# First attention: q projected transposed two groups ahead and regrouped through device memory, k and v projected for four and three heads at once

**Profile.** One profiled execution on the slowest core, in us unless ns is written; L12 is line 12 of the kernel. 1 busy time (PEld: TensorE's weight loads), 2 busy tenths in 40 slices (PEclk: granted clock), 3 DMA queues, 4 the chain that ended last, 5 costly groups with the idle time before them and its releaser, 6 DMA issues.

```text
span 341.4 us, 6827 instructions; the slowest of 8 cores (337.3 to 341.4 us)
## 1 busy us (share of the span) xinstructions
PE 326.4 (96%) x2189; PEld 265.5 (78%) x2189; DVE 235.6 (69%) x745; ACT 209.1 (61%) x547; POOL 166.6 (49%) x160
## 2 busy tenths in 40 slices
PE   8969999999999999999999999999999999989993
PEld 3749778796877869779687878887998867749992
DVE  2578888898888897888853125754176878634974
ACT  3266978889888897878874402573435888812430
POOL 0634147259577686837310331069855994401431
PEclk9989999999999999999999999998999999999987
DMA  7359511223102011110111100402153222000000
GB/s 181 111 164 273 182 43 37 76 60 81 59 24 62 21 34 62 31 58 18 39 58 33 33 0 0 156 0 101 40 187 121 61 67 61 2 2 0 4 0 31
DMA packets 10707, 21.96 MB, mean 64 GB/s; under 512 B 3632, under 2 KB 4272, under 8 KB 10288
## 3 DMA queue, kind: packets, MB, share of 16 engines
q1 hardware_dynamic: 10672, 21.53, 20.9%
HBM read 21.00 MB, written 0.52 MB: 63 GB/s over the span
## 4 chain that ended last, share of the span: by engine, by line
PE 76%; DVE 8%; POOL 7%; issue 6%; ACT 2%; POOLq 0%; DVEq 0%; ACTq 0%
PE bank L405 11%; PE bank L374 9%; PE bank L419 8%; PE bank L390 7%; PE bank L339 7%; PE bank L1003 6%; PE bank L1589 5%; POOL a_qk L765 3%; PE bank L362 3%; PE bank L1283 3%; PE bank L1270 3%; PE bank L136 2%; PE bank L1031 2%; PE bank L1305 2%; PE bank L1602 1%
## 5 line engine op out<-in xcount | busy, mean ns | idle before, releaser
L536 ACT ACTIVATE a_probs<-bank,a_nmax 128x256 f32<-128x256 f32 (+3 forms) x128 | 66.6, 531 | 13.3 <-DVE a_nmax L632 11.1
L632 DVE CUSTOM_DVE_ANT_0 bank<-bank,mask_rows 128x256 f32<-128x256 f32 (+3 forms) x128 | 60.6, 507 | 9.3 <-PE bank L374 8.9
L374 PE MATMUL bank<-a_k_t,a_q_t 128*128 128x256 f32 (+2 forms) x256 | 62.1, 351 | 2.4 <-ACT a_probs L536 1.2
L765 POOL TENSOR_TENSOR a_qk<-a_q_cos,a_q_sin 128x320 f32<-128x320 f32 x32 | 28.0, 876 | 48.1 <-DVE a_q_sin L624 48.1
L544 ACT COPY a_probs_t<-bank 128x512 f32<-128x512 f32 x64 | 36.6, 588 | 22.7 <-PE bank L390 21.5
L390 PE MATMUL bank<-ident,a_probs 128*128 128x128 f32 x320 | 47.5, 276 | 0.0
L374 PEld LDWEIGHTS bank<-a_k_t,a_q_t 128*128 128x128 f32 x256 | 38.6, 192 | 7.1 <-issue 4.9
L390 PEld LDWEIGHTS bank<-ident,a_probs 128*128 128x128 f32 x320 | 38.7, 142 | 4.8 <-ACT a_probs L536 1.2
L339 PE MATMUL bank<-a_w_qkv,x_t 128*128 128x384 f32 x192 | 40.0, 347 | 0.9 <-issue 0.9
L405 PE MATMUL bank<-a_probs_t,a_v 128*64 128x512 f32 (+3 forms) x256 | 38.0, 439 | 0.1
L339 PEld LDWEIGHTS bank<-a_w_qkv,x_t 128*128 128x128 f32 x192 | 32.8, 190 | 2.1 <-issue 1.1
(11 more groups left out here) (173 smaller groups left out, 632.0 us busy)
## 6 DMA issues: line engine op xcount, KB each, us to landing
a_spread<-a_by_row SPq DMA_DIRECT2D x16, 256.0 KB
a_w_raw<-in_w_qkv SPq DMA_DIRECT2D x8, 384.0 KB, 6.3
w_raw<-in_w_experts SPq DMA_DIRECT2D x5, 512.0 KB, 3.6
a_ug_raw<-in_w_ug SPq DMA_DIRECT2D x8, 256.0 KB, 8.6
a_w_out<-in_w_o SPq DMA_DIRECT2D x1, 2048.0 KB, 14.5
raw_room<-in_w_experts SPq DMA_DIRECT2D x4, 512.0 KB, 4.6
down<-in_w_dp SPq DMA_DIRECT2D x1, 1024.0 KB, 7.9
raw_room<-in_w_qk SPq DMA_DIRECT2D x1, 1024.0 KB, 6.0
```

The lines of the kernel that those rows point to most:

```text
L374: mm = pe.matmul(s_bank[c][:, col:col + wide], q_t[:, h, t * P:(t + 1) * P], k_t[m][:, 0:wide], start=(m == 0 and (t, col) == tiles[0]), s ...
L536: e = act.activation(probs[:, h % 2, PROB_AT[t]:PROB_AT[t] + w], s_bank[c][:, col:col + w], ACT.Exp, bias=nmax[:, h % 2, t:t + 1], scale=- ...
L632: m = dve.tensor_tensor_reduce(at, at, mask_rows[:, T - (t + 1) * P:], -1.0, -MASKED, ALU.add, ALU.min, nmax[:, h % 2, t:t + 1])
L765: pool.tensor_tensor(qk[:, t, 0:QK, :].rearrange("p h d -> p (h d)"), q_cos[:, t % 2, :], q_sin[:, t % 2, :], ALU.add)
```

**Timings so far.**

| what | value |
|---|---|
| time, median of 3 runs | 343.61 us (342.28 to 343.9) |
| profiled execution, its time and its span | 343.26 us, 341.4 us |
| TensorE busy | 326.4 us (96%) |
| VectorE, ScalarE, GpSimd busy | 235.6, 209.1, 166.6 us |
| TensorE's share of the chain that ended last | 76% |
| 110 to 130 us: TensorE, VectorE, ScalarE, GpSimd busy of 20 us | 19.72, 17.19, 16.89, 14.88 us |
| load of 1024 KB (w_dp), issue to landing | 7.9 us |
| DMA queues, share of 16 engines over the span | 20.9% |

**Reference program.**

```python
q = (x @ Wq).reshape(B, T, HQ, DH).transpose(0, 2, 1, 3)
kv = (x @ Wkv).reshape(B, T, 2, HK, DH)
k, v = kv[:, :, 0], kv[:, :, 1]          # each repeated for 4 query heads
q = q * cos + _rotate_half(q) * sin
k = k * cos + _rotate_half(k) * sin
scores = einsum('bhqd,bhkd->bhqk', q, k) * scale     # causal
attn = softmax(scores)
out = einsum('bhqk,bhkd->bhqd', attn, v)
x = _layernorm(x + out @ Wo)
# then a feed-forward layer, a second attention, a mixture of experts
```

**Modification.** q is projected transposed: the weights of 32 columns of each of four heads (first or second halves) are the stationary operand, all 512 positions move, and one bank holds one half of the rotation of four heads. VectorE multiplies by transposed tables of cos and sin, GpSimd sums, the result is stored to device memory (q_store) and read back, four reads of 32 partitions each, so that a head's 64 rows stand together twice. GpSimd rounds it and VectorE takes the rest. This is done two groups ahead. k and v of groups 1 to 4 are projected at once, those of 5 to 7 at once; k goes through k_store in the same way, one group read back at a time. Group 0 is still projected by rows and transposed. The transposes of q and k of groups 1 to 7 are gone; eight transposes turn the tables at the start. The spread of the reciprocals is now two transfers with 64 rows outermost instead of one with two. Some tiles share memory with others. The diff, cut to its core:

```diff
-            RAW, RING = 3, 2
-            w_raw = tmp("w_raw", [P, RAW, KC, COLS])
-            w_qkv = [tmp(f"w_qkv{n}", [P, RING, KC, COLS], F32R) for n in range(2)]
+            RAW, RING = 2, 2
+            HD = DH // 2
+            PER = P // HD
+            LATE = G0 - 1 - PER
+            w_raw = tmp("w_raw", [P, RAW, KC * HEADS, DH])
+            w_q = [tmp(f"w_q{n}", [P, RING, 2, KC * P], F32R) for n in range(2)]
             w_out = tmp("w_out", [P, HQ * DH // P, D])
-            rope = tmp("rope", [P, 2, TT, DH])
-            q_cos = tmp("q_cos", [P, 2, QK_COLS])
-            q_sin = tmp("q_sin", [P, 2, QK_COLS])
-            qk = tmp("qk", [P, TT, HEADS + 2, DH])
-            V_RING = 3
-            v = tmp("v", [P, V_RING, TT, DH])
+            cos_t, sin_t = tmp("cos_t", [P, T]), tmp("sin_t", [P, T])
+            q_rot = tmp("q_rot", [P, 4, T])
+            q_rows = tmp("q_rows", [P, HEADS, T])
+            v_start = tmp("v_start", [P, TT, DH])
+            v_late = tmp("v_late", [P, TT, LATE * DH])
...
+            q_store = nc.dram_tensor("a0_q_store", (2, HEADS, HD, T), F32, kind="Internal").ap()
+            k_store = [nc.dram_tensor(f"a0_k_store{n}", (2, PER, HD, T), F32, kind="Internal").ap() for n in range(2)]
...
+            K_AT, V_AT = (0, 2), (1, 3)
...
+                def store_q(g):
+                    sp.wait_ge(q_summed, 2 * g)
+                    after(sp, q_in, MOVES * (g - 1))
+                    sp.dma_start(q_store.rearrange("s h d t -> (h d) s t"), q_rot[:, 0:2, :]).then_inc(q_out, 16)
+                def place_q(g):
+                    sp.wait_ge(q_out, 16 * g)
+                    sp.wait_ge(*((q_t_ready, g * HEADS) if g > 1 else (qk_turned, 3)))
+                    for n in range(4):
+                        sp.dma_start(q_rows[n * HD:(n + 1) * HD], q_store[n % 2].rearrange("h d t -> d h t")).then_inc(q_in, 16)
+                def store_k(ph):
+                    sp.wait_ge(k_summed, 2 * (ph + 1))
+                    sp.dma_start(k_store[ph].rearrange("s g d t -> (g d) s t"), o_t[:, K_ROT_AT:K_ROT_AT + 2, :]).then_inc(k_out, 16)
+                def place_k(g):
+                    ph, j = divmod(g - 1, PER)
+                    sp.wait_ge(k_out, 16 * (ph + 1))
+                    sp.wait_ge(k_rounded, g)
+                    if g == 1:
+                        sp.wait_ge(x_t_ready, 1)
+                    if g == 3:
+                        sp.wait_ge(kv_split, 4)
+                    if g == PER + 1:
+                        sp.wait_ge(v_done, 4)
+                    for n in range(4):
+                        sp.dma_start(k_rows(g)[n * HD:(n + 1) * HD], k_store[ph][n % 2, j]).then_inc(k_in, 16)
...
-                    sp.dma_start(spread[:, n, :], by_row[n][0:2 * TT].rearrange("(h s) t j -> h (s t j)", h=2).rearrange(
-                        "h (o f) -> h o f", o=1).to_broadcast([2, DH, T])).then_inc(spread_in[n], 16)
+                    for h in range(2):
+                        row = by_row[n][h * TT:(h + 1) * TT].rearrange("(o s) t j -> o (s t j)", o=1)
+                        sp.dma_start(spread[h * DH:(h + 1) * DH, n, :], row.to_broadcast([DH, T])).then_inc(spread_in[n], 16)
...
+                store_k(0)
+                store_q(1)
+                place_k(1)
+                place_q(1)
+                sp.dma_start(x_all[:], x_rows).then_inc(rows_in, 16)
+                load_kv(1)
+                load_group(3)
...
-                    spread_rinv(i, 0)
-                    if RAW + 2 + i < G0:
-                        load_group(RAW + 2 + i)
-                    spread_rinv(i, 1)
+                    store_rows(i, 0)
+                    spread_rows(i, 0)
+                    if i == K_AT[1]:
+                        store_k(1)
+                    if i + 2 < G0:
+                        store_q(i + 2)
+                    if 0 < i < LAST:
+                        place_k(i + 1)
+                    if i + 4 < G0:
+                        load_group(i + 4)
+                    if i + 2 < G0:
+                        place_q(i + 2)
+                    store_rows(i, 1)
+                    spread_rows(i, 1)
+                    if i == 0:
+                        sp.dma_start(w_out[:], w_o0).then_inc(out_in, 16)
...
-                def turn_qk(i, n):
-
-                    pe.wait_ge(qk_ready, i * TT + TT)
-                    at = HEADS if n == 0 else 2 * (n - 1)
-                    if n == 2:
-                        pe.wait_ge(v_read, i * TT + TT)
-                    elif i:
-
-                        pe.wait_ge(taken[n], (i - 1) * HEADS + 3)
-                    for t in range(TT):
-                        src = qk[:, t, at:at + 2, :].rearrange("p h r -> p (h r)")
-                        mm = pe.transpose(qk_bank[n][:, t * P:(t + 1) * P], src, ident[:])
-                    mm.then_inc(qk_turned[n], 1)
+                def misc_free(q, k, v):
+                    after(pe, q_taken, q)
+                    after(pe, k_taken, k)
+                    after(pe, v_ready, v)
+                def project_q(g, s):
+                    pe.wait_ge(w_split, g + 1)
+                    for m, n, kc in q_terms:
+                        mm = pe.matmul(q_bank(g, s)[:], w_q[m][:, g % RING, s, kc * P:(kc + 1) * P], x_t[n][:, kc, :],
+                                       start=(m, n, kc) == q_terms[0], stop=(m, n, kc) == q_terms[-1])
+                    mm.then_inc(q_done, 1)
...
+                def project_v(ph, n):
+                    pe.wait_ge(kv_split, 2 * ph + 2)
+                    for t in (2 * n, 2 * n + 1):
+                        for s, m, kc in x_terms:
+                            mm = pe.matmul(misc[:, (t % 2) * PER * DH:(t % 2 + 1) * PER * DH], x_t[s][:, kc, t * P:(t + 1) * P],
+                                           w_v[m][:, kc, :], start=(s, m, kc) == x_terms[0], stop=(s, m, kc) == x_terms[-1])
+                    mm.then_inc(v_done, 1)
...
+                for n in range(2):
+                    for t in range(TT):
+                        mm = pe.transpose(table_bank[n][:, t * P:(t + 1) * P], rope_rows[:, n, t, :], ident[:])
+                    mm.then_inc(tables, 1)
...
+                    def beside(slot):
+                        if i == 0:
+                            if slot == 0:
+                                pe.wait_ge(q_t_ready, HEADS)
+                                project_k(0, 0)
+                                pe.wait_ge(tables, TABLES)
+                                project_k(0, 1)
+                            if slot == 1:
+                                misc_free(0, 1, 0)
+                                project_q(1, 0)
+                                misc_free(0, 3, 0)
+                                project_q(1, 1)
+                            if slot >= 4:
+                                misc_free((1, 4)[slot - 4], 0, 0)
+                                project_q(2, slot - 4)
+                            return
+                        if i + 2 < G0 and slot in (1, 2):
+                            before_q = 3 * (i + 1) + slot - 1
+                            misc_free(before_q, 3 if i == K_AT[1] + 1 else 0, TT + 2 if i == V_AT[0] + 1 else TT + 4 if i == V_AT[1] + 1 else 0)
+                            project_q(i + 2, slot - 1)
+                        if i in V_AT and slot in (3, 4):
+                            ph = V_AT.index(i)
+                            misc_free(3 * (i + 2), 6 if ph else 0, TT + 2 * ph + slot - 3)
+                            project_v(ph, slot - 3)
+                        if i == K_AT[1] and slot in (3, 4):
+                            misc_free(3 * (i + 2), 3 + slot - 3, 0)
+                            project_k(1, slot - 3)
+                        if i == LAST and slot < TT:
+                            put_out(0, AT_SLOT[slot], AT_SLOT[slot + 1])
...
+                def round_k(g):
+                    act.wait_ge(k_in, MOVES * g)
+                    for c in range(CHUNKS):
+                        act.wait_ge(scored[c], g * HEADS)
+                    act.activation(k_t[0][:], k_rows(g), ACT.Copy, scale=SCALE0).then_inc(k_rounded, 1)
...
-                        round_qk(i + 1, 0)
-                        round_qk(i + 1, 1)
+                        round_k(i + 1)
                     exp(i, 3, 1)
                     exp(i, 3, 0)
-                    if i < LAST:
-                        round_qk(i + 1, 2)
...
+                def take_q(g, s):
+                    dve.wait_ge(q_done, 2 * (g - 1) + s + 1)
+                    if s == 0:
+                        after(dve, q_out, 16 * (g - 1))
+                    first = dve.tensor_tensor(q_rot[:, 2 * s, :], q_bank(g, s)[:], (cos_t, sin_t)[s][:], ALU.mult)
+                    if s:
+                        first.then_inc(q_taken, 1)
+                    dve.tensor_tensor(q_rot[:, 2 * s + 1, :], q_bank(g, s)[:], (sin_t, cos_t)[s][:], ALU.mult).then_inc(q_taken, 1)
...
+                def rest_q(g, h):
```

(128 more changed lines are left out.)

277 lines of the change are left out of this document (177 added, 100 removed).

**Effect.** Run time went up by 21.0%.

The changed kernel took 414.86 us (median of 4 runs, 413.91 to 415.73) against 343.75 us before: ratio 1.2096, 95% interval 1.2053 to 1.2139, so 71 us slower. One of the four executions before, 360.26 us, was in the chip's slower state and is left out of the ratio. The forecast was 366 us, with a range up to 384 us: the side was right, the size was missed.

What follows compares the result with a forecast made beforehand. The prediction took the loop of q and k through device memory on SyncE's queue, not TensorE, as the limit: 343.6 + 24 (five groups) + 5 (first group) - 2 (seventh) - 5 (overlap) = 366 us, range 343 to 384 us.

Steps and rivals of the forecast that it cites:

- this chain: Loop of q and k through device memory, in order on SyncE's one queue, expected to replace TensorE as the limit.
- The sum of one turn: Loop from the last rest of q of one group to the next: about 25.5 us against 20.7 us.
- 5 us taken off for overlap: Whole kernel: part of the loop overlaps better than its steps added one after another, 5 us less.
- the serial sum: Loop steps added one after another, about 25.5 us a group, before the 5 us subtracted for overlap.
- five equal groups: Five groups each take about 25.5 us instead of 20.7 us, together 24 us more.
- The first pass: First group: k, q of group one and its placement must follow one another, about 5 us more.
- the reads of q as a link of the loop: Each turn includes four issues placing the next q, 0.53 us each, with the row-sum store up to 4 us later behind q.
- the last group: Seventh group: wins 2 us.
- TensorE's saving: Fewer projection matmuls and transposes: about 1.4 us in each of seven groups, near 10 us, less 1 us for table transposes.

**Why the prediction had the side right and the size wrong.**

The forecast was 366 us, range 343 to 384; the kernel took 414.86 us against 343.75. The mechanism was foreseen, its sum was mis-sized. Measured from one group's rest of k to the next on the slowest core, the excess over before was 16.9 us up to group 1 (forecast 5), 53.5 us over the next five groups (forecast 24), 2.9 us in the last (forecast 2 us won), and nothing was gained back by overlap (forecast 5).

**The main cause, foreseen.** The loss is the order of the transfers' issues: the read of k that a group needs stands in SyncE's program behind its wait for the row sums and for a q that is needed two groups later, and these waits end only late in the group. ScalarE then stood 48.0 us in all for k, and TensorE 56.0 us for the exponentials behind it. With the reads of k moved to the start of a group, ScalarE's wait for k fell to 7.9 us, and the same work and the same bytes took 381.62 us, 33 us less. The prediction named this chain and this reason. The Trainium skill, page DMA: Bandwidth & Descriptors, section Anatomy of one DMA — SWDGE (gpsimd) path, says that DMA engines do not wait on semaphores and that any such wait happens on the issuing sequencer before dispatch. The trace agrees, here for transfers that SyncE issues: the four issues of k lie at 179.96 us, right behind the store of q at 179.48 us, for data stored at 121 us.

**The sum of one turn, nearly right.** One turn of this chain, from one read of q to the next, was put at 25.5 us and measured 28.4 us: four issues of q 1.8 (forecast 2.1), the store of row sums behind them 5.0 (forecast 2.0 to 6.6; some 3.3 to make the sum), their spread over the partitions 4.9 (forecast 3), GpSimd's five operations 6.0 (forecast 6.2), the store of q 0.5, the reads of k 3.7 (forecast 4.3), from the rounding of k to the last rest of q 6.4 (forecast 6). The store and the spread make up the difference.

**Mis-sized: 5 us taken off for overlap.** The forecast took the serial sum and then subtracted 5 us, as part of it would overlap. No row said so, and in the turn measured above every step waited for the one before. The serial sum alone would have given 371 us.

**Mis-sized: the groups are not alike.** It priced five equal groups at 4.8 us more each, 24 us. They took 17.3, 13.9, 7.9, 7.7 and 6.7 us more than before, 53.5 us. So the step that failed most is this one, by 29.5 of the 49 us. The last three are near what a turn of 28.4 us gives. The first two carry what the change bundles, the projections of k and v for several heads at once: GpSimd's rests of the k and v weights stand ahead of its second normalising and of the sums of q, and wait for ScalarE's roundings (6.91 us in one group, 5.00 us in the next), and in the second of them the sums of k, 2.5 us, go ahead of the store of k. The forecast spread this work evenly. With the reads of k moved, the first three of these groups still took 12.2, 3.7 and 9.0 us more than before, so part of the excess is not k's wait. That these roundings and sums cost it is read from the trace; they were not moved by themselves, and the cause of this part is argued, not shown.

**Missed: a second wait of the same kind.** The first pass was priced at 5 us more and took 16.9 us more (54.5 against 37.7 us). ScalarE stood 13 us in it for q weights whose load SyncE issued only behind the first stores and reads of q and k. With that load moved up alone, the first group's rest of k came at 42.3 us, yet the time was 410.35 us in one run: the first q lands at 47 to 48.5 us in both, and the next group took 2.5 us longer. With k and all weight loads moved ahead, the excess over before was 31.9 us in one run on another chip, against 39.6 us with k alone.

**Wrong: the reads of q as a link of the loop.** The forecast let the loop run through the reads of the next q. With these reads left out the kernel still took 407.93 us, and a turn still took 24.2 us against 20.7 us before: it closes from the rounding of k through the row sums and the store of q to the next read of k. With the row sums issued ahead of the reads of q, the waits only moved.

**Missed sign: the last group.** With little left to do on TensorE it was to win 2 us and it lost 2.9 us, since its k too is read late; with the reads of k moved it took 20.5 us against 20.7 us.

**TensorE's saving, there but not collected.** Here is one group of the kernel before, and below it one of the kernel with only the reads of k moved, in which no k and v are projected. Both ran at a granted clock of 1.00. The columns are the stretch, its length, the busy us of TensorE, its weight loads, VectorE, ScalarE and GpSimd, the clock, and the share and GB/s of the DMA engines:

```profile
99.80:120.50 20.70, 20.50 (x142) 16.39 (x141) 18.06 (x62) 17.36 (x50) 14.84 (x15) 1.00 0.14 41
```

```profile
141.00:162.40 21.40, 17.68 (x118) 13.26 (x116) 18.80 (x52) 14.70 (x43) 9.95 (x9) 1.00 0.37 94
```

TensorE had 2.8 us less to do, and the group took 0.7 us longer: VectorE was now the busiest engine. With the reads of q left out as well, the last three groups took 19.8 to 21.5 us against 20.7 us, so even with k in time the lighter projections gave back at most 1 us a group.

**The clock, a smaller part.** From group 4 to group 7 the changed kernel took 79.5 us at a granted clock of 0.88, TensorE busy for 55.8 us; with the reads of k moved it took 63.6 us at 1.00, TensorE busy for 51.2 us. So at most 4.6 of the 15.9 us between them are TensorE working at the lower clock, and the clock rose when the holes closed.

**Open.** After k and weights are moved, 32 us over before remain. On the slowest core 17 us lie between the rests of k of groups 1 and 2 (37.9 against 20.7 us). The trace shows GpSimd waiting 10.0 us for the first q there, which ends at 47.8 us, 5.6 us behind the start of that stretch, so this wait can't be all of it. Another 10 us lie in the two groups behind, with the k and v work (25.4 and 26.0 us), and 4.5 us ahead of group 1. None of these was tried alone, so their causes are only argued.

**What to carry to other kernels.**

Where one engine issues all transfers in program order, write down for each wait what stands behind it, and put transfers whose data has long been ready ahead of any wait for a value needed later; here four issues a group in the wrong place cost 33 us. A chain through several engines and memory is summed serially and compared with the length of a stage; nothing is taken off for overlap unless a row shows it. And work that is bundled for some stages is priced in those stages, not on average. A saving on the busiest engine is worth only the distance to the next one, here VectorE.

**What the runs showed of the hardware that was not expected.**

VectorE's rests of q and k became slower beside a busy GpSimd when their first operand moved from a bank of PSUM to SBUF, though their shape stayed. Groups of instructions of the kernel before from 130 to 210 us:

```profile
L673 DVE TENSOR_TENSOR a_q_t<-bank,a_q_t 64x512 fp32r<-64x512 f32 x8 | 5.5, 689 | 0.3
```

The same for the kernel with k read first:

```profile
L863 DVE TENSOR_TENSOR a_q_t<-a_q_rows,a_q_t 64x512 fp32r<-64x512 f32 x16 | 17.4, 1087 | 0.7 <-POOL a_q_t L1046 0.2
L867 DVE SCALAR_TENSOR_TENSOR a_k_t<-a_o_t,a_k_t 128x512 fp32r<-128x512 f32 x4 | 6.0, 1500 | 0.0
```

and one of them in that kernel's timeline, beside what GpSimd did:

```profile
166.22 5.12 POOL L1076 TENSOR_TENSOR down<-down 128x1024 f32<-128x1024 f32 x2
...
166.94 2.18 DVE L863 TENSOR_TENSOR a_q_t<-a_q_rows,a_q_t 64x512 fp32r<-64x512 f32 x1
```

689 ns became 1087 ns on average and 2.18 us while GpSimd summed two parts of an SBUF tile. The Trainium skill, page SBUF — State Buffer, section Who interferes with whom, says that a VectorE instruction with two SBUF inputs contends with a GpSimd instruction that reads SBUF, and one with at most one such input doesn't, outside the two-port modes. The trace agrees on both sides: 683 to 696 ns in every instance of the kernel before, whose first operand lay in a bank. The place alone costs nothing: at 170.24 us of the changed kernel, with GpSimd idle, such a rest with both operands in SBUF took 0.69 us. In two pairs of that kernel the one that began later was slowed: at 158.18 us a rest took 0.69 us and GpSimd's multiplication, begun 0.05 us behind it, 1.78 us; at 173.48 us the multiplication began first and took 1.27 us, and the rest begun at 174.01 us took 1.29 us. 28 such rests at 378 ns more (1067 against 689 ns from 40 to 210 us) are some 11 us of VectorE. In the lighter groups, where it is the busiest engine, this may be part of what hides TensorE's saving; it was not tried alone.

The store of the row sums, 16 KB, took 5.0 us from its issue to the next (163.55 to 168.56 us) behind the 1 MB of q, and 2.0 us where nothing was ahead of it (in the run with the row sums first, 171.41 to 173.38 us). In one turn of the changed kernel, GpSimd's multiplication began 4.9 us after the issue of the spread with 64 rows outermost (168.56 to 173.48 us); before, with two rows outermost, it began 8.9 us after (167.75 to 176.61 us), GpSimd waiting for the transfer both times. The Trainium skill, page DMA: Bandwidth & Descriptors, section Rules for kernel authors, says that an outermost dimension of size below 16 confines a transfer to at most as many engines. This pair of numbers agrees with it; the spread was not changed by itself.
